# A four-layer gated decoder: small constants loaded from ScalarE's queue, and two of four blocks of x normalised on ScalarE

### Which function is being tuned?

```python
def _layernorm(x, axis=-1, eps=1e-05):
    m = jnp.mean(x, axis=axis, keepdims=True)
    v = jnp.var(x, axis=axis, keepdims=True)
    return (x - m) / jnp.sqrt(v + eps)

x = x + tanh(g_xattn[0]) * L0_xattn(_layernorm(x), ctx, ctx, ...)   # 16 heads
x = x + tanh(g_ffn[0])   * L0_ffn(_layernorm(x), ...)               # 8 experts + a shared one
x = x + tanh(g_xattn[1]) * L1_xattn(ctx, ctx, _layernorm(x), ...)
x = x + tanh(g_ffn[1])   * L1_ffn(_layernorm(x), ...)               # 4 experts
x = x + tanh(g_xattn[2]) * L2_xattn(_layernorm(x), ctx, ctx, ...)   # linear attention
x = x + tanh(g_ffn[2])   * L2_ffn(_layernorm(x), ...)               # three trees, then attention
x = x + tanh(g_xattn[3]) * L3_xattn(_layernorm(x), ctx, ctx, ...)
x = x + tanh(g_ffn[3])   * L3_ffn(_layernorm(x), ...)
```

### What was edited?

The six small constants are issued from ScalarE's queue, at the start of ScalarE's part, and no longer from SyncE's between the first and the second block. Blocks 1 and 3 of x are normalised by ScalarE (`x * rstd + (-mean * rstd)`, the second term from one more product on GpSimd), behind the stores of the block's ctx; blocks 0 and 2 stay with VectorE. VectorE now takes the statistics of two blocks and then normalises the even one; ahead of the statistics of blocks 2 and 3 it waits until the earlier block of the same buffer is normalised. `result_on_act` and the branches for `on_act` are in the program already, at L269, L278 and L289.

```diff
--- before.py
+++ after.py
@@ -365,7 +365,7 @@
             ctx_in = [psem(f"ctx_in{b}") for b in range(NB)]
             turned = psem("setup_turned")
             kept = psem("setup_kept")
-            nrm = [Norm(f"setup_norm{i}", 1, 4, 4 * i) for i in range(2)]
+            nrm = [Norm(f"setup_norm{i}", 1, 4, 4 * i, on_act=i == 1) for i in range(2)]
             xs4 = [hbuf[:, (2 + i) * 1024:(3 + i) * 1024].rearrange("p (t d) -> p t d", t=4) for i in range(2)]
             ctx_tok = wbuf[:, 1].rearrange("p (t d) -> p t d", t=NT)
 
@@ -380,12 +380,6 @@
                         tiles = slice(blk * 4, blk * 4 + 4)
                         sp.dma_start(x_tok[:, tiles, :], a["x"].rearrange("(t p) d -> p t d", p=P)[:, tiles, :]).then_inc(x_in[blk], 16)
                         sp.dma_start(ctx_tok[:, tiles, :], a["ctx"].rearrange("(t p) d -> p t d", p=P)[:, tiles, :]).then_inc(ctx_in[blk], 16)
-                        if blk == 0:
-                            for dst, src in ((cols, "cols"), (gatew, "gatew"), (rep, "rep")):
-                                sp.dma_start(dst[:], a[src]).then_inc(ld_const, 16)
-                            sp.dma_start(bvT[:, :], a["rows"][0:1, :].rearrange("o (k p) -> p (o k)", p=P), allow_slow_non_contiguous=True).then_inc(ld_const, 16)
-                            sp.dma_start(gates[:, :], a["g"].unsqueeze(0).broadcast_to([P, 8])).then_inc(ld_const, 16)
-                            sp.dma_start(small[:, :], a["small"].unsqueeze(0).broadcast_to([P, NSMALL])).then_inc(ld_const, 16)
                     load_att(sp, 0, 0)
                     load_rows(sp, rowsA, "attn0", ld_rowsA)
                     load_rows(sp, rowsF, "ffn0", ld_rowsF)
@@ -434,14 +428,20 @@
                             dve.wait_ge(turned, turning(blk - 2, "x", 1) + 1)
                         nrm[blk % 2].result(dve, blk // 2, 0, lambda t: xs4[blk % 2][:, t, :], lambda t: x_tok[:, blk * 4 + t, :])
 
-                    statistics(0)
-                    for blk in range(NB):
-                        if blk + 1 < NB:
-                            statistics(blk + 1)
+                    for blk in range(0, NB, 2):
+                        for i in range(2):
+                            if blk:
+                                dve.wait_ge(nrm[i].link, nrm[i].done(0, 0))
+                            statistics(blk + i)
                         result(blk)
 
                 @block.scalar
                 def _(act):
+                    for dst, src in ((cols, "cols"), (gatew, "gatew"), (rep, "rep")):
+                        act.dma_start(dst[:], a[src]).then_inc(ld_const, 16)
+                    act.dma_start(bvT[:, :], a["rows"][0:1, :].rearrange("o (k p) -> p (o k)", p=P), allow_slow_non_contiguous=True).then_inc(ld_const, 16)
+                    act.dma_start(gates[:, :], a["g"].unsqueeze(0).broadcast_to([P, 8])).then_inc(ld_const, 16)
+                    act.dma_start(small[:, :], a["small"].unsqueeze(0).broadcast_to([P, NSMALL])).then_inc(ld_const, 16)
                     act.wait_ge(ld_const, 96)
                     act.activation(gates[:, :], gates[:, :], ACT.Tanh).then_inc(got_gates, 1)
                     go = 0
@@ -451,8 +451,15 @@
                         go += g
                     act.mul(qbias[:, 0:2], cols[:, COLS["L0_bq"][0]:COLS["L0_bq"][0] + 2], HD ** -0.5)
                     act.mul(qbias[:, 2:4], cols[:, COLS["L3_bq"][0]:COLS["L3_bq"][0] + 2], D ** -0.5)
+                    def result(blk):
+                        if blk >= 2:
+                            act.wait_ge(turned, turning(blk - 2, "x", 1) + 1)
+                        nrm[blk % 2].result_on_act(act, blk // 2, 0, lambda t: xs4[blk % 2][:, t, :], lambda t: x_tok[:, blk * 4 + t, :])
+
                     for blk in range(NB):
                         for kind, dst in (("ctx", ctxT), ("x", xnT)):
+                            if blk % 2 and kind == "x":
+                                result(blk)
                             for u in range(2):
                                 no = turning(blk, kind, u)
                                 act.wait_ge(turned, no + 1)
```

### Where does the old version spend its time?

The page is one execution under the profiler, slowest core; times in us unless marked ns, Lnnn a source line. Parts: engine busy times, 40 slices in busy tenths (PEclk is TensorE's granted clock), DMA queues, the critical chain, the costliest instruction groups (busy, mean ns, idle before and its releaser), DMA issues. The chain is left out here.

```text
span 1547.5 us, 28992 instructions
## 1 busy us (share of the span) xinstructions
PE 1387.5 (90%) x9586; PEld 1121.6 (72%) x9587; DVE 683.4 (44%) x2234; ACT 660.2 (43%) x1482; POOL 507.0 (33%) x563
## 2 busy tenths in 40 slices
PE   5999987999999999979997999986677988888798
PEld 3567765789999997647775889984455776666687
DVE  4666733400000003557772510015852655448885
ACT  3255543144444443226664344434243444335452
POOL 4355541022222221033322122215407744322530
PEclk9799998999999999969999999996889999899899
DMA  9600004545665654000000956540034876110000
GB/s 287 168 1 2 2 2 163 177 153 194 212 194 195 210 192 135 28 7 22 15 15 1 290 182 206 198 139 1 1 134 151 273 245 215 51 55 1 1 28 27
DMA packets 114273, 176.92 MB, mean 114 GB/s; under 512 B 20571, under 2 KB 90861, under 8 KB 113529
## 3 DMA queue, kind: packets, MB, share of 16 engines
q1 hardware_dynamic: 103999, 147.40, 30.1%
q0 software_dynamic: 10176, 28.24, 5.1%
HBM read 136.21 MB, written 39.35 MB: 113 GB/s over the span
## 5 line engine op out<-in xcount | busy, mean ns | idle before, releaser
L1442 ACT ACTIVATE kT<-ps,b_sb 128x128 f32<-128x128 f32 x312 | 114.6, 367 | 155.8 <-PE ps L1557 134.7
L718 ACT ACTIVATE wbuf<-ps 128x512 f32<-128x512 f32 (+1 forms) x256 | 123.6, 542 | 84.7 <-PE ps L963 84.2
L1557 PEld LDWEIGHTS ps<-qT,wbuf 128*128 128x128 f32 x1248 | 145.4, 192 | 3.9 <-issue 1.9
L1557 PE MATMUL ps<-qT,wbuf 128*128 128x128 f32 x1248 | 145.7, 275 | 1.7 <-issue 1.7
L1567 PE MATMUL ps<-L0f_second,kT 128*128 x624 | 141.1, 379 | 0.0
L277 POOL TENSOR_TENSOR sm<-sm,mhalf 128x4 f32<-128x4 f32 (+1 forms) x40 | 43.1, 1079 | 261.4 <-DVE sm L272 261.4
L1567 PEld LDWEIGHTS ps<-L0f_second,kT 128*128 128x128 f32 x624 | 115.5, 190 | 14.1
L963 PE MATMUL ps<-nmT_r,sel_r 32*128 32x256 f32 (+1 forms) x512 | 110.1, 425 | 0.0
L765 DVE CUSTOM_DVE_ANT_0 ps<-ps,ts 128x128 f32<-128x128 f32 (+1 forms) x256 | 83.1, 390 | 46.1 <-PE ps L939 46.1
L768 DVE TENSOR_REDUCE nmax<-ps 128x2 f32<-128x512 f32 x128 | 80.4, 683 | 31.8 <-PE ps L939 30.7
L1385 POOL DMA_INDIRECT qT<-expert_rows,rowt x39 | 38.0, 974 | 149.2 <-PE ps L1546 106.5
(11 more groups left out here) (457 smaller groups left out, 3150.6 us busy)
## 6 DMA issues: line engine op xcount, KB each, us to landing
wbuf<-in_L_w SPq DMA_DIRECT2D x66, 1024.0 KB, 10.2
tree_rows<-rt SPq DMA_DIRECT2D x3, 3151.0 KB, 24.1
prob<-tree_rows SPq DMA_DIRECT2D x69, 137.0 KB
tree_outputs<-probT SPq DMA_DIRECT2D x69, 128.0 KB
L0f_second<-in_L_w SPq DMA_DIRECT2D x8, 1024.0 KB, 9.2
ts<-in_L_b SPq DMA_DIRECT2D x58, 128.0 KB, 3.2
wbuf<-in_L_rec SPq DMA_DIRECT2D x3, 2048.0 KB, 10.0
expert_rows<-vbuf SPq DMA_DIRECT2D x2, 2048.0 KB, 9.0
```

Source lines behind the costliest of these rows:

```text
L718: act.activation(PT[:, k, :, q0:], ps[:, a_bank("ST", b, k), :].rearrange("p (h s) -> p h s", h=2)[:, :, q0:], ACT.Exp, scale=scale).then_ ...
L1442: act.activation(hs[:, f, :], hidden(f), func, bias=b1_sb[:, v, f:f + 1]).then_inc(h_in, 1)
L1557: ins = pe.matmul(hidden(f), first[v][:, kk, f * P:(f + 1) * P], xgT[:, kk, :], start=(kk == 0), stop=(kk == KD - 1))
```

### How long did it take before?

| | |
|---|---|
| median of 3 runs | 1544.42 us (1541.49 to 1549.04) |
| profiled execution | 1549.25 us, span 1547.5 us, granted clock 0.948 |
| busy share of the span | PE 90%, PEld 72%, DVE 44%, ACT 43%, POOL 33% |
| setup, 0 to 27.26 us | PE 11.26, DVE 14.51, ACT 10.91, POOL 8.53 us busy; DMA share 0.91, 288 GB/s |
| what follows, 27.26 to 1547.5 us | PE 1376.22, DVE 668.85, ACT 649.27, POOL 498.44 us busy; granted clock 0.95 |

### What was predicted before the run?

The prediction took the setup's chain across VectorE, TensorE and ScalarE as the bound: an earlier start, given back by ScalarE's queue, ends at about 29.4 instead of 26.46 us, about 3 us more; 1547 us, range 1540 to 1553.

### What happened to the run time?

Run time went up by 0.6%.

| | before | after |
|---|---|---|
| median | 1543.83 us (1539.91 to 1549.04, 10 runs) | 1553.32 us (1548.73 to 1556.12, 10 runs) |
| ratio | | 1.006, 95% interval 1.0043 to 1.0076 |
| profiled execution, its span | 1549.25 us, 1547.5 us | 1556.12 us, 1554.3 us |
| next stage begins (GpSimd's first clearing in it) | 27.27 us | 31.40 us |

The account below looks back on a forecast made before the run.

Parts of the forecast that it names:

- TensorE's full clock: Near the setup's end: TensorE turns block 2 of x and block 3 of ctx at full clock, in 2.0 us.
- within 0.5%: Whole kernel: the outcome of a time within 0.5% of before, chance 0.88, against faster 0.04 and slower 0.08.
- The second block of x comes 2.8 us earlier.: Start of the setup: issued at 1.82 instead of 5.21 us, its statistics move forward 2.8 us, at best 3.4.
- ScalarE has block 1 ready at 19.1 us.: Mid-setup: behind the stores of ctx 1, ending at 16.9 us, ScalarE's four operations take some 2.2 us: 19.1.
- Block 2 of x is ready at 22.9 us: Setup: after block 3's statistics (2.4 us), VectorE normalises block 2 (1.4 us): ready at 22.9 us, before at 22.7.
- The setup grows by about 3 us.: Whole setup: last store at about 29.4 us with overlap, before 26.46; growth about 3 us, 0.2% of the time.
- Nothing behind it changes.: Stages behind the setup: no change in time from this edit.
- A slower end, of 1553 us, could come from late constants and a low clock.: Setup: competing constants delay ScalarE's first stores several us and TensorE's clock stays low: about 1553 us; slower had chance 0.08.

Follow-up runs that it names:

- ScalarE's normalisation alone: Against the kernel before, ScalarE normalises blocks 1 and 3, and the six constants stay in SyncE's queue behind block 0: 1553.79 us against 1546.58, ratio 1.0052.

### Why was the prediction wrong?

**Main cause.** The setup ends later because ScalarE normalises blocks 1 and 3 in its program order behind the stores of the same block's ctx, and both VectorE's next statistics and TensorE's transposes wait for that. The next stage began at 31.40 us in one trace of the changed kernel and at 30.29 us in another, against 27.27 us before: 4.1 and 3.0 us. With the normalisation moved ahead of those stores, and nothing else changed, it began at 27.88 us and the time was that of the kernel before (ratio 0.9998, 0.9979 to 1.0017). TensorE ran the transposes of block 2 of x and block 3 of ctx equally fast in that run (1.10 and 1.04 us) and in the second trace of the changed kernel (1.14 and 1.04 us), so the 2.4 us between 27.88 and 30.29 us are not that clock's: the order is what the two kernels differ in.

The forecast had this mechanism, but put the time at 1547 us with a range up to 1553; measured were 1553.32 us, a ratio of 1.006 (1.0043 to 1.0076), and in a second session 1.0031 (1.0012 to 1.0049). Two terms of its sum failed. It put what lies behind the setup at nothing, without a reason, and some 5 of the first session's 9.5 us are not in the setup. And it took TensorE's full clock for the transposes near the setup's end, which ran at 1.2 GHz in one of two traces and cost some 1.5 us there. The most likely outcome failed with them: "within 0.5%" had 0.88, and the first measurement says 0.6%. The second says 0.3%, so the miss is also one of a few us, on a kernel whose single executions spread over 9 to 13 us.

Point by point:

- *The second block of x comes 2.8 us earlier.* Right: its statistics began at 8.64 us (8.8 by the forecast, 11.67 before), and TensorE turned block 0 at 12.41 us (12.6; 15.43 before).
- *ScalarE has block 1 ready at 19.1 us.* Nearly: at 18.67 us. Its four operations took 2.06 us, not 2.2, since each of 0.587 us overlaps the next. (The sum had slips that nearly cancel: two turnings of 1.97 us from 12.6 us end at 16.5 and not at 16.4, and four operations of 0.586 us are 2.3 us end to end.) ScalarE's queue is what holds them: they started at 16.61 us, while the factors from GpSimd were ready at 12.67 us. The Trainium skill, "PSUM — Partial Sum Buffer", section "Engine vs sequencer instructions", calls ScalarE's queue strict FIFO; the trace agrees, with these 3.9 us between ready and started.
- *Block 2 of x is ready at 22.9 us, then TensorE takes 2.0 us to transpose it and block 3 of ctx, "at full clock".* This step failed in the first trace. Block 2 was ready at 22.44 us, but the sixteen transposes took 1.97 + 1.91 us: TensorE ran at 1.2 GHz, with the clock granted at half from 19.8 us on for 6.8 us. It put the last store at 30.59 us, not 29.4. In the second trace of the same kernel the granted clock of 20 to 30 us was 0.84 and not 0.67, the two took 1.14 + 1.04 us, and the last store ended at 29.49 us, which is the forecast's sum. From block 2 ready to the last store it was 8.15 us in the first trace and 6.63 in the second (22.86 to 29.49 us). So the clock was worth 1.5 us, in one execution and not in another.
- *The setup grows by about 3 us.* 4.1 and 3.0 us. This size was right within 1.1 us, as far as single traces tell: with nothing changed ahead of it the last store of the kernel with the delay ended 0.6 us later than before.
- *"Nothing behind it changes."* The step that failed for the time. Of the 9.5 us between the medians only some 4 to 5 are the setup and the first projections (the first matmuls of the next stage). The traces show a further growth in later stages; the table gives how much later the same instruction of ScalarE starts than in the trace of the kernel before, in us, near five points of time:

| kernel | 150 us | 600 us | 750 us | 950 us | 1500 us |
|---|---|---|---|---|---|
| changed | 4.7 | 5.1 | 7.0 | 8.8 | 6.8 |
| changed, second session | 2.7 | 2.4 | 3.3 | 5.1 | 3.3 |
| changed, TensorE kept busy | 5.2 | 3.9 | 4.4 | 6.2 | 4.1 |
| ScalarE's normalisation alone | 10.3 | 9.0 | 9.6 | 11.4 | 7.5 |
| ScalarE normalises ahead of the stores | 0.8 | -0.6 | -0.1 | 1.7 | -2.2 |
| constants alone | -1.2 | -1.2 | -1.2 | -0.8 | -6.8 |
| a delay alone | 3.0 | 3.0 | 3.0 | 2.9 | 2.9 |

- "Kept busy" is the changed kernel with transposes of the identity in TensorE's gaps, "a delay alone" the kernel before with eight more copies on ScalarE at the end of the setup. Between 600 and 950 us every kernel in which ScalarE normalises in the setup lost 2.3 to 3.7 us, and the two others -0.1 and 0.4. In their traces stretches at 1.2 GHz are longer there (30.7 and 27.3 us around 670 us in the changed kernel, 23.9 before). Between 950 and 1500 us 1.8 to 3.9 us of it came back in these, and 6.0 us with the constants alone. Each kernel has one trace in a session, and the execution traced of the kernel before took 1549.25 us where the median is 1543.83, so the comparison at the end leans on one draw. What is shown is that a delay of 3.0 us alone moves nothing there, and that the kernel which normalises ahead of the stores has the 2.3 us too and yet no loss in the medians.
- The granted clocks of all executions tell what the excess goes with. In 50 executions of the kernel before, the 35 and 15 measured beside the experiments, the mean granted clock was 0.949 in both; the fastest (1541.37 us) had 0.952 and the slowest (1554.48 us) 0.943. The changed kernel had 0.944 in its first ten executions and 0.945 in its second ten, the kernel that normalises ahead of the stores 0.947, and the one with the delay alone 0.947. By the traces TensorE ran at 1.2 GHz for about 161 us before and for 183 and 176 us in the changed kernel, and of these 22 and 15 us more only 10.2 and 6.8 lie ahead of 40 us. TensorE's matmuls were busy for 1395.6 us and not 1387.5, with the same 9586 instructions. An estimate from the 50 executions: a us more at 1.2 GHz went with some 0.4 us of time, so the mean clocks of the changed kernel's two sessions, some 15 and 10 us more at 1.2 GHz, go with 6 and 4 us, the setup's part included. So the excess goes with a lower clock of TensorE, and the difference between the sessions in part. Why the clock is lower in later stages is open; no run here isolates it.
- *A slower end, of 1553 us, could come from late constants and a low clock.* The time came out so, and that is in part luck: the low clock came, for 1.5 us in one trace, but the constants did not set the path in it. They were issued from 0.79 us on and were all there at 11.28 us, against 9.23 before, though issued earlier. The last one in the view of DMAs (KB, median us from issue to landing), before the change:

```profile
small<-in_small SPq DMA_DIRECT2D x1, 24.5 KB, 4.5
```

  And after it:

```profile
small<-in_small ACTq DMA_DIRECT2D x1, 24.5 KB, 7.3
```

- The Trainium skill, "DMA: Bandwidth & Descriptors", section "Issuing engines are not separate DMA queues", says that DMAs of all issuing engines interleave on the same 16 DMA engines. The trace agrees as far as it goes: from its own queue, beside the blocks of x and ctx, this load took 7.3 us and not 4.5. One pair of traces says little of the size: over all traces the constants were there at 9.23 to 12.13 us from SyncE's queue (three traces) and at 11.28 to 13.86 us from ScalarE's (five). In the first trace of the change it was off the path all the same: ScalarE's first stores moved from 10.18 to 12.23 us, and what sets the end stands behind the transposes of block 0 of x at 12.41 us. In the run with TensorE kept busy, where they were there only at 13.86 us, ScalarE's stores followed each other from 14.81 us to the normalisation at 17.68 us without a wait for TensorE, so there the constants did hold it up.

### What carries over to other kernels?

Work moved to an idle engine can cost more than its own length, through what stands ahead of it in that engine's order: here two pieces of 2.06 us on an engine that was idle a good half of the time made the setup 3 to 4 us longer, because each stood behind two stores that wait for TensorE, and moving them ahead of these took the cost away. Even then nothing was won: the kernel that only loads the constants from ScalarE's queue, and leaves all of x with VectorE, measured a ratio of 0.9987, the one that also normalises on ScalarE in the better order 0.9998, and neither interval excludes no difference. Where the engine that loses the work had it ready at once (VectorE normalised block 3 straight behind block 2), moving it makes a hand-over out of what was none. For effects of a few us in 1550, measure twice, and look at the granted clock of every execution: one kernel gave 1.006 and 1.0031 in two sessions.

### What did the runs show of the hardware?

- The same kernel had its clock at 1.2 GHz at 22.5 us in one execution (transposes of a block 1.97 us) and at 2.4 GHz in another (1.14 us). Putting 26 transposes into TensorE's gaps, which left 1.95 us of one and 1.69 us of another, did not change the granted clock of 20 to 30 us (0.83, and 0.84 without).
- The granted clock of a trace can start too high: it reads 1.00 for 10 to 20 us of the kernel before, where a block's transposes took 1.97 us; from 20.8 us on, where the records begin, they took 1.04 us.
- Executions of one kernel differ by their clock: in 50 of the kernel before the time ran from 1541.37 us at a mean granted clock of 0.952 to 1554.48 us at 0.943.
- The first eight matmuls of the next stage took 6.05 and 6.54 us in the changed kernel, 5.25 before, with the granted clock of 30 to 40 us at 0.66 in both (0.95 before). Little of it reached the path: in the second trace the scores began at 41.82 us, 3.3 us later than before, where the stage itself had begun 3.0 us later, since GpSimd's four operations of 6.19 us stand between.
- Eight plain copies of 128x256 on ScalarE took 2.59 us, 0.32 us each; four with a bias and a scale from SBUF took 2.06 us, 0.51 us each.
